# Attention denominators: the sum over keys made once and added by VectorE, with the start of the stage and two lists rearranged

### Which function is being tuned?

```python
xn = layernorm(x)
# attention; qn, kn: normalised queries and keys, vN = [1, v] / N
kv_mod = einsum('bhni,bhnj,bhne->bhije', kn, kn, vN)
kv     = einsum('bhnd,bhne->bhde', kn, vN)
y = 0.5 * einsum('bhni,bhnj,bhije->bhne', qn, qn, kv_mod) \
    + scale**2 * einsum('bhnd,bhde->bhne', qn, kv) + scale**4 * sum(vN)
y_norm, y = y[..., :1], y[..., 1:]
y = y / y_norm                       # the denominator: one per row and head
x = x + gnn(xn, src, dst) + (y @ Wproj.T + bproj)
# experts
logits = layernorm(x) @ gate_w + gate_b
idx, prb = argmax and its softmax probability
x = x + expert[idx](layernorm(x)) * prb     # capacity-limited
```

### What was edited?

- gram_rows no longer starts each of its two groups with a matmul of ones64 by s_two (the sum over keys, as a high and a low part, spread over rows). That matmul runs once, ahead of the first pair; VectorE copies its result to s_row. For each pair VectorE adds s_row to what gram_rows left in p_dp, and then multiplies by the queries; before, it multiplied straight from p_dp.
- In ScalarE's list the routing's exponential (rex) moves from behind the fourth square to behind the eviction turned_f.
- alr_table is written tile by tile in the first stage, on the same queue as the table, and no longer in one transfer at that stage's end. The fills of the slots go to the end of each tile's list. The constants of the attention stage are brought in over tiles 44 to 47 (the selections in three parts) in place of all at tile 45, and the copy of the selections is one tile later.
- scaled(1, 1), high(1, 1) and low(1, 1), the second pair's queries, are made ahead of the first step.
- s_two takes memory that is later y_t's; s_row is new.

```diff
@@ -293,7 +293,7 @@
         s_met = [sem("met_dve"), sem("met_pool")]
         s_acc0 = sem("s_acc0")
         b_ini, b_src, b_sel = sem("b_ini"), sem("b_src"), sem("b_sel")
-        BRING = 45
+        BRING = 44
         XT0 = 2 * PT
         KK = 3
 
@@ -341,23 +341,23 @@
             sp.wait_ge(s_init, 2)
 
             def step(t, u, div):
+                if inside(t + 6, TILES):
+                    sp.wait_ge(s_x[u], (div(0, 2) + 3) * 16)
+                    sp.dma_start(x_all[:, t + 6, :], x_v[:, t + 6, :]).then_inc(s_x[u], 16)
+                if isinstance(t, int) and BRING <= t < BRING + 4:
+                    sp.wait_ge(s_prep, 10)
+                    sp.wait_ge(s_whi, 5)
+                    bring(sp, t - BRING)
+                if inside(t - 1, TILES):
+                    sp.wait_ge(s_xt, t)
+                    sp.dma_start(table_v[:, t - 1, :], t_st[:, 1 - u, :]).then_inc(s_tst[1 - u], 16)
+                    sp.wait_ge(s_alr, t)
+                    sp.dma_start(alr_v[:, t - 1, :], alr[:, t - 1, :]).then_inc(s_zero, 16)
                 if inside(t, FILLS_A):
                     sp.dma_start(slots[bass.ds(t * BLANK, BLANK), :].rearrange("(p i) d -> p i d", i=BI_A),
                                  blank[:]).then_inc(s_zero, 16)
-                if inside(t + 6, TILES):
-                    sp.wait_ge(s_x[u], (div(0, 2) + 3) * 16)
-                    sp.dma_start(x_all[:, t + 6, :], x_v[:, t + 6, :]).then_inc(s_x[u], 16)
-                if isinstance(t, int) and t == BRING:
-                    sp.wait_ge(s_prep, 10)
-                    sp.wait_ge(s_whi, 5)
-                    bring(sp)
-                if inside(t - 1, TILES):
-                    sp.wait_ge(s_xt, t)
-                    sp.dma_start(table_v[:, t - 1, :], t_st[:, 1 - u, :]).then_inc(s_tst[1 - u], 16)
             run(sp, 0, TILES + 1, step)
-            sp.wait_ge(s_alr, TILES)
-            sp.dma_start(alr_v, alr[:]).then_inc(s_zero, 16)
-            sp.wait_ge(s_zero, 16 * (FILLS_A + 1))
+            sp.wait_ge(s_zero, 16 * (FILLS_A + TILES))
             sp.wait_ge(s_tst[0], 16 * TILES // 2)
             sp.wait_ge(s_tst[1], 16 * TILES // 2)
 
@@ -447,8 +447,8 @@
                     act.wait_ge(s_ssm, t + 1)
                     wait(act, s_qn, t - 1)
                     act.activation(norm[:, u, :], ssm[:, u, :], ACT.Sqrt).then_inc(s_norm, 1)
-                if isinstance(t, int) and t == BRING + 2:
-                    act.wait_ge(b_src, 16)
+                if isinstance(t, int) and t == BRING + 4:
+                    act.wait_ge(b_src, 48)
                     act.activation(sel[:].rearrange("p s m -> p (s m)"), sel_raw, ACT.Copy).then_inc(b_sel, 1)
                 if inside(t + 2, TILES):
                     act.wait_ge(s_tp, t + 3)
@@ -679,11 +679,13 @@
         row = sb("row", [PT, 4, 2, RW])
         rows = sb("rows", [PT, 2, 2, TW])
         rec_T = sb("rec_T", [128, 2, G, NP])
+        with ExitStack() as lead:
+            s_two = lead.enter_context(nc.sbuf_tensor("s_two", [128, D], F32R))
         y_t = sb("y_t", [128, 2, G, NP])
         prod = sb("prod", [PT, 2, GH, GD])
         half = sb("half", [PT, 2, 2, GD])
         tmp = sb("tmp", [PT, 2, GD])
-        s_two = sb("s_two", [128, D], F32R)
+        s_row = sb("s_row", [PT, D])
         lg = sb("lg", [PT, 2, 4, E])
         lgb, rd, rex, rw = (sb(n, [PT, 2, E]) for n in ("lgb", "rd", "rex", "rw"))
         pm = sb("pm", [PT, 2, E])
@@ -749,13 +751,16 @@
 
             return 0 if inside(j - 2, PAIR_N) else 2, 4 if inside(j - 3, PAIR_N) else 2
 
-        def bring(sp):
-
-            sp.dma_start(sel_raw, pair_sel).then_inc(b_src, 16)
-            sp.dma_start(wproj[:], wprojT.rearrange("(g p) n -> p g n", p=128)).then_inc(b_ld, 16)
-            sp.dma_start(bproj_t[:], bproj.partition_broadcast(PT)).then_inc(b_ld, 16)
-            sp.dma_start(gate_t[:], gate_w.rearrange("(k p) n -> p k n", p=128)).then_inc(b_ld, 16)
-            sp.dma_start(gateb_t[:], gate_b.partition_broadcast(PT)).then_inc(b_ld, 16)
+        def bring(sp, n):
+
+            if n < 3:
+                part = slice(n * 512, (n + 1) * 512)
+                sp.dma_start(sel_raw[:, part], pair_sel[:, part]).then_inc(b_src, 16)
+            else:
+                sp.dma_start(wproj[:], wprojT.rearrange("(g p) n -> p g n", p=128)).then_inc(b_ld, 16)
+                sp.dma_start(bproj_t[:], bproj.partition_broadcast(PT)).then_inc(b_ld, 16)
+                sp.dma_start(gate_t[:], gate_w.rearrange("(k p) n -> p k n", p=128)).then_inc(b_ld, 16)
+                sp.dma_start(gateb_t[:], gate_b.partition_broadcast(PT)).then_inc(b_ld, 16)
 
         def sync_b(sp):
 
@@ -775,7 +780,7 @@
             pool.wait_ge(b_ini, 6)
             pool.wait_ge(s_tst[0], 16 * TILES // 2)
             pool.wait_ge(s_tst[1], 16 * TILES // 2)
-            pool.wait_ge(s_zero, 16 * (FILLS_A + 1))
+            pool.wait_ge(s_zero, 16 * (FILLS_A + TILES))
 
             def step(j, r, div):
                 p = r % 2
@@ -868,12 +873,6 @@
                     turned(j, p, 1)
                     square(j, p, 2)
                     square(j, p, 3)
-                if isinstance(j, int) and j == 0:
-                    high(1, 1)
-                if inside(j - 3, PAIR_N):
-                    act.wait_ge(s_rd, j - 2)
-                    wait(act, s_gt, j - 3)
-                    act.activation(rex[:], rd[:], ACT.Exp).then_inc(s_rex, 1)
                 if nxt:
                     turned(j + 1, 1 - p, 0)
                 if main:
@@ -885,6 +884,10 @@
                                    ACT.Copy).then_inc(s_recE, 1)
                 if nxt:
                     turned_f(j + 1, 1 - p)
+                if inside(j - 3, PAIR_N):
+                    act.wait_ge(s_rd, j - 2)
+                    wait(act, s_gt, j - 3)
+                    act.activation(rex[:], rd[:], ACT.Exp).then_inc(s_rex, 1)
                 if main:
                     act.wait_ge(s_gs, j + 1)
                     wait(act, s_gp, j)
@@ -917,8 +920,9 @@
             act.activation(coef[:, 1, :, :].rearrange("p c m -> p (c m)"), p_y[1][:, :], ACT.Copy,
                            scale=0.5).then_inc(s_acc, 1)
             act.wait_ge(s_two_s, 1)
-            act.wait_ge(s_zero, 16 * (FILLS_A + 1))
+            act.wait_ge(s_zero, 16 * (FILLS_A + TILES))
             act.activation(s_two[:], p_dp[:, 0:D], ACT.Copy).then_inc(s_two_d, 1)
+            high(1, 1)
             run(act, 0, PAIR_N + 3, step)
 
         def turn_first(pe):
@@ -1001,13 +1005,12 @@
                 if isinstance(j, int) and j == 0:
                     pe.wait_ge(s_two_d, 2)
                     pe.wait_ge(s_fin, FIN_C5)
+                    pe.matmul(p_dp[0:PT, 0:D], ones64[:], s_two[:], start=True, stop=True).then_inc(s_two_s, 1)
+                    pe.wait_ge(s_two_d, 3)
                 for u in range(2):
-                    pe.matmul(p_dp[0:PT, u * D:(u + 1) * D], ones64[:], s_two[:], start=True, stop=False,
-                              skip_group_check=True)
                     for g in range(G):
                         mm = pe.matmul(p_dp[0:PT, u * D + g * 128:u * D + (g + 1) * 128],
-                                       q_fT[:, p, g, u * PT:(u + 1) * PT], gram[:, g, :], start=False, stop=True,
-                                       skip_group_check=True)
+                                       q_fT[:, p, g, u * PT:(u + 1) * PT], gram[:, g, :], start=True, stop=True)
                 mm.then_inc(s_gram, 1)
 
             def spread_rec(j):
@@ -1234,20 +1237,26 @@
                     for u in range(2):
                         dve.bn_aggr(row[:, (r - 2) % 4, u, MEAN:VAR + 1], st2[:, u, :]).then_inc(s_mv2, 1)
                 if inside(j, PAIR_N):
+                    if isinstance(j, int) and j == 0:
+                        dve.wait_ge(s_two_s, 2)
+                        dve.tensor_copy(s_row[:], p_dp[0:PT, 0:D]).then_inc(s_two_d, 1)
+                        dve.wait_ge(s_two_d, 3)
                     dve.wait_ge(s_gram, j + 1)
                     wait(dve, s_recT, j)
-                    dve.tensor_tensor(qg[:], p_dp[0:PT, :].rearrange("p (h d) -> p h d", d=HD),
-                                      q_st[:, p, :].rearrange("p (h d) -> p h d", d=HD), ALU.mult).then_inc(s_qg, 1)
+                    dve.tensor_tensor(qg[:].rearrange("p (t h) d -> p t (h d)", t=2),
+                                      p_dp[0:PT, :].rearrange("p (t d) -> p t d", t=2),
+                                      s_row[:].unsqueeze(1).to_broadcast([PT, 2, D]), ALU.add).then_inc(s_red, 1)
+                    dve.wait_ge(s_red, 2 * j + 1)
+                    dve.tensor_tensor(qg[:], qg[:], q_st[:, p, :].rearrange("p (h d) -> p h d", d=HD),
+                                      ALU.mult).then_inc(s_qg, 1)
                     dve.wait_ge(s_qg, j + 1)
                     dve.tensor_reduce(den[:], qg[:], AX_X, ALU.add).then_inc(s_red, 1)
```

(7 more changed lines are left out.)

### What did one profiled run look like?

One profiled execution on the slowest core, in us unless ns is written; L12 is line 12 of the kernel. 1 busy time (PEld: TensorE's weight loads), 2 busy tenths in 40 slices (PEclk: granted clock), 3 DMA queues, 4 the chain that ended last, 5 costly groups with the idle time before them and its releaser, 6 DMA issues. The chain is left out here.

```text
span 1174.9 us, 29557 instructions
## 1 busy us (share of the span) xinstructions
PE 1084.2 (92%) x9881; PEld 837.2 (71%) x9881; DVE 849.6 (72%) x2235; ACT 727.7 (62%) x1513; POOL 617.8 (53%) x612
## 2 busy tenths in 40 slices
PE   5999999999859999999999999349999999999992
PEld 4677666666636777666676666339989998899992
DVE  5999999999636777777777777435676767777753
ACT  4665666666447767777667766136676666667662
POOL 4888888788555666666666664300124223222323
PEclk8999999999979999999999999669999999999997
DMA  4222222223211122211112114131233223332200
GB/s 118 74 73 72 72 73 72 72 72 98 40 20 28 45 49 55 52 43 51 50 49 53 42 40 149 42 98 48 70 95 90 80 72 93 95 79 72 73 15 16
DMA packets 72195, 76.43 MB, mean 65 GB/s; under 512 B 30030, under 2 KB 59343, under 8 KB 72006
## 3 DMA queue, kind: packets, MB, share of 16 engines
q1 hardware_dynamic: 44800, 55.90, 16.2%
q0 software_dynamic: 26896, 19.11, 7.0%
q10 hardware_dynamic: 432, 0.57, 0.2%
HBM read 42.29 MB, written 35.80 MB: 66 GB/s over the span
## 5 line engine op out<-in xcount | busy, mean ns | idle before, releaser
L1506 POOL DMA_INDIRECT out<-res,token x64 | 98.3, 1536 | 307.1 <-DVE res L1679 292.5
L838 ACT ACTIVATE sq<-p_sel 128x1000 f32<-128x1000 f32 x200 | 201.9, 1011 | 71.0 <-PE p_sel L959 70.6
L391 POOL TENSOR_TENSOR feat<-qk_ext 125x544 f32<-125x544 f32 x150 | 179.0, 1223 | 27.5 <-ACT qk_ext L420 27.2
L1624 DVE TENSOR_TENSOR h_lo<-h,h_hi 128x492 fp32r<-128x492 f32 x128 | 84.8, 666 | 98.2 <-ACT h_hi L1532 97.7
L1603 PE MATMUL p_o<-w_hi,h_hi 128*123 128x256 f32 x512 | 146.2, 286 | 1.2 <-DVE h_lo L1624 1.2
L1603 PE MATMUL p_o<-w_hi,h_lo 128*123 128x256 f32 x512 | 143.8, 281 | 0.0
L1603 PE MATMUL p_o<-w_lo,h_hi 128*123 128x256 f32 x512 | 143.7, 281 | 0.0
L1528 ACT ACTIVATE h<-p_h,b_now 128x492 f32<-128x492 f32 x128 | 85.1, 665 | 75.1 <-PE p_h L1580 67.3
L576 DVE TENSOR_TENSOR feat<-p_k,qk_ext 125x2176 f32<-125x2176 f32 x50 | 121.2, 2424 | 10.3 <-ACT qk_ext L420 6.1
L975 PE MATMUL p_y<-sq,coef 128*32 128x250 f32 x1600 | 106.4, 384 | 2.4 <-ACT sq L838 2.1
L552 PE MATMUL p_acc<-feat,v 125*32 125x512 f32 x800 | 105.1, 599 | 2.0 <-POOL kv L398 2.0
(11 more groups left out here) (228 smaller groups left out, 2777.4 us busy)
## 6 DMA issues: line engine op xcount, KB each, us to landing
q_all<-in_w SPq DMA_DIRECT2D x16, 1024.0 KB, 9.7
slots<-blank SPq DMA_DIRECT2D x48, 167.2 KB
slot_rows<-slots SPq DMA_DIRECT2D x16, 501.6 KB
table<-t_st SPq DMA_DIRECT2D x50, 127.0 KB
x_all<-in_x SPq DMA_DIRECT2D x50, 125.0 KB
out<-row SPq DMA_DIRECT2D x25, 250.0 KB
out<-res,token POOLq DMA_INDIRECT x64, 5.2
q_all<-in_b SPq DMA_DIRECT2D x1, 984.0 KB
```

Source lines behind the costliest of these rows:

```text
L391: pool.tensor_tensor(products(u, h, h + 1), held_k(u, h, h + 1), shifted_k(u, h, h + 1), ALU.mult).then_inc(s_kkp, 1)
L838: act.activation(sq[:, g, r:r + 2, 2 * h:2 * h + 2, :].rearrange("p r c n -> p r (c n)"), bank[:].rearrange("p (r n) -> p r n", r=2)[:, :, ...
L1506: pool.indirect_dma_start(out, bass.IndirectOffsetOnAxis(ap=token[:, (2 * p + b - 2) % 4, i:i + 1], axis=0), res[:, b, i, :], None, bounds ...
L1624: dve.tensor_tensor(h_lo[:, c % 4, :], h32[:, c % 4, :], h_hi[:, c % 4, :].bitcast(F32), ALU.subtract).then_inc(s_hlo, 1)
```

### What were the times without the change?

| | |
|---|---|
| median of 3 runs | 1177.01 us |
| the profiled execution's own time / its span | 1176.93 us / 1174.9 us |
| mean granted TensorE clock | 0.965 |
| PE busy | 1084.2 us (92%) |
| DVE busy | 849.6 us (72%) |
| ACT busy | 727.7 us (62%) |
| POOL busy | 617.8 us (53%) |
| DMA, mean | 65 GB/s |

### What did the forecast say?

The prediction took TensorE's list to set the attention stage's pace, VectorE's chain close behind, and one transfer to tie its start. It summed 1177 - 5 (start) + 0 (pairs) = 1172 us, range 1163 to 1180.

### Did it help?

Change in run time: +2.3%.

The changed kernel takes 1204.71 us (median of 4 runs, 1202.57 to 1205.23) against 1177.74 us for the kernel before on the same chip. The ratio is 1.023, with a 95% interval of 1.0216 to 1.0243: 27 us slower.

What follows compares the result with a forecast made beforehand.

Steps and rivals of the forecast that it cites:

- The start, -5 us: Start of the attention stage: ScalarE's 9.4 us and TensorE's 7.6 us waits nearly go, about 3 us given back; net -5 us.
- Written tile by tile, that table is in memory when the last tile ends: End of the first stage: alr_table is already written, so ScalarE's 9.4 us and TensorE's 7.6 us waits nearly go.
- The rival, that the fills' new place does it: First stage, from a follow-up's forecast: fills behind the table's store delay the stores; 327 us stays, total 1204 to 1212 us.
- 0 us a pair, between -0.4 and +0.4: Attention-stage pairs: VectorE takes back what TensorE gave; 0 us a pair, or -10 to +10 us over 25 pairs.
- VectorE's term: Attention-stage pairs: VectorE's chain gains one operation of 0.69 us, about 0.5 us of it hidden.
- The hidden half micro-second: Attention-stage pairs: small operation L1244, beside GpSimd's L786, would end at about the same time if begun 0.7 us later.
- the way by which the loss reaches TensorE: Attention-stage pairs: VectorE's chain goes on to the gather's exponential, the seventh square and a contraction; no separate size.
- TensorE's saving of 0.2 us a pair: Attention-stage pairs: TensorE loses two matmuls a pair; at most 0.4 us goes, 0.2 us likely since loads overlap.
- The routing's exponential later in ScalarE's list: Attention-stage pairs: ScalarE no longer stands 1.35 us at rex; no separate term in the sum.
- The strongest way to the slower side: Attention-stage pairs: VectorE's chain becomes the pace, 0.5 us a pair, 12 us, total 1184 us; slower by over 0.2%: 0.19.

### Why was the prediction wrong?

1172 us was forecast, with 1163 to 1180 us as the range; 1204.7 us was measured.

**The main cause is two costs, each shown by putting its part back.** Writing alr_table tile by tile sends 125 packets of 16 bytes a tile through the queue that also carries the loads and the table's stores; with it in one transfer again the first stage was 21.9 us shorter and the kernel took 1189.1 us. Adding the sum on VectorE made VectorE stand longer behind GpSimd's addition of a bias; with the sum put back in the matmuls as well the kernel took 11.4 us less, 1177.7 us, the time of before. By stages the changed kernel lost 17.3 us in the first stage and 20.6 us over the 24 later pairs of the attention stage, and won 3.9 us at that stage's start and 5.5 us in its first pair.

**The start, -5 us: near, by its own mark.** TensorE's wait for the coefficients and the sum fell from 7.6 us to 1.7 us, and the start up to the first matmul of the denominators is 3.9 us shorter. But the second pair's queries, made ahead, were counted as a cost alone. In the kernel before TensorE stood 3.0 us for them in the first pair, which is now 5.5 us shorter; that gain has no term in the sum.

**"Written tile by tile, that table is in memory when the last tile ends", at no price: this step failed.** The transfers were counted at their gain alone. In the first stage of the kernel before, SyncE stood 0.9 us at the issue of a fill, 1.8 us at a store and 2.2 us at a load (medians, 100 to 300 us), with a list of three transfers that filled the tile's 5.9 us: its queue had nothing left. (While the queue has room an issue is short: with alr_table in one transfer the fills and the table's stores took SyncE 0.24 to 0.26 us each from 40 to 100 us, and 1.1 and 1.4 us in the median from 100 us on.) With the small packets in it a tile takes mostly 6.0 to 7.2 us. When each tile's transfer carried one row, with as many transfers as in the changed kernel, the last projection came at 306.7 us; with 125 rows it came at 327.8 us. So the price is the packets', not the issue's. The rival, that the fills' new place does it, falls: with the fills first again the last projection came at 341.5 us, with alr_table in one transfer and the fills in their new place at 305.9 us.

The Trainium skill's DMA: Bandwidth & Descriptors, section "Why a DMA increments its semaphore by 16 and not by 1", says that a transfer issued from SyncE is split over the largest number of engines up to 16 that divides the slowest dimension of both its sides; for 125 partitions that would be 5, and for the 82 of a fill it would be 2. The trace agrees: while a table store ran alone the queue used 31.1% of 16 engines, which is 5.0, and while a fill ran alone 13.1%, which is 2.1. If the fills' two engines are among the five of the rest, each of them has 41 packets of a fill and 50 of a load and a store a tile; at 0.088 and 0.049 us a packet, as in these two stretches (2.2 us for 50 packets, two at a time; 0.5 us for 51, five at a time), that is about 6 us (an estimate), the whole of the 5.9 us tile. No run here shows which engines a transfer used, and none changes the shape of the fills.

**"0 us a pair, between -0.4 and +0.4": wrong, the size of VectorE's term.** It was priced at one more operation of 0.69 us, 0.5 us of it hidden where a small operation already stood behind GpSimd's addition of a bias. Measured, the later pairs take 0.9 us more each, and VectorE's chain grew by 1.5 us: 0.69 us for the addition, 0.56 us because the multiplication takes 1.25 us instead of 0.69 us, and 0.26 us more at the small operation. The hidden half micro-second never came: what was missed is that GpSimd's addition follows VectorE (its list runs on from the gather weights that VectorE makes), so it moved back along with the chain and met it again. And the multiplication, which had read PSUM and SBUF, now reads SBUF twice and can be blocked too: in the timeline it took 2.38 us where GpSimd's addition ran beside it. The forecast named the way by which the loss reaches TensorE (the gather's exponential, the square behind it, a contraction), and the trace shows it: 12.2 us of waits for that square from 420 to 720 us, none before. That TensorE's saving of 0.2 us a pair would balance it was wrong.

That it is the blocking and not the added work is what narrowing GpSimd's addition from 256 to 8 columns speaks for: the multiplication fell to 0.71 us, the small operation to 0.18 us, and the later pairs to 15.9 us each, against 16.0 us before and 16.9 us in the changed kernel, with the added operation in place. That edit also shortens GpSimd's own list by 1.0 us a pair, which no run takes apart from it.

The Trainium skill's SBUF — State Buffer, section "Who interferes with whom", gives the rule: VectorE and GpSimd share a pair of ports under an exclusive lock, which a VectorE instruction with two SBUF inputs needs against a GpSimd instruction that reads SBUF, as do tensor_scalar and copy in a two-port mode, while one with at most one SBUF input outside those modes does not. The trace agrees: beside GpSimd's addition the multiplication from PSUM keeps its 0.69 us before, the one from SBUF takes up to 2.38 us, and the small operation ends with GpSimd's.

**The routing's exponential later in ScalarE's list: right that it removes ScalarE's wait, but it won nothing that the runs show.** The wait ahead of it, 22.6 us from 420 to 720 us, is gone. With it in its new place and both other parts put back the 24 later pairs take 377.9 us against 369.6 us before, and the small operation behind GpSimd's addition 1.22 us against 0.54 us. So of the changed kernel's 20.6 us in these pairs some 11 us are the sum's (390.2 us with it on VectorE, 379.0 us with it back in the matmuls), and about 8 us come from what is left. The exponential's new place is the suspect, and was not tested alone.

**The strongest way to the slower side** was named as VectorE's chain becoming the pace, at 12 us over the pairs. That chain is the way the loss took and about the size of the sum's share, but it was held to be the less likely case, at 0.5 us a pair where 0.9 us were measured, and it was summed against the 5 us of the start with no loss in the first stage.

Still open: the first stage with 125 rows a tile ended at 327.8, 334.1 and 340.9 us in three kernels that have the same instructions there (the last two ran on one chip), while each kernel's total repeated within 6 us. Without the small packets it ended between 305.9 and 310.5 us in four kernels. The spread came with them, and it shows in the fills: their packets took 100, 102 and 112 ns in the mean in these three (150 to 290 us), and 93 ns in each of the four. What lengthens them no run shows.

### What carries over to other kernels?

Before a transfer is cut into many small ones to take it off the path at a stage's end, look at how long the issuing engine stands at each issue: where the queue fills the iteration already, even 2 KB more in 125 packets costs every iteration. Look also at the queue's share while one transfer runs alone: 22% of 16 engines looks idle, but a fill used only two of them. Before an operand moves from PSUM to SBUF, or an operation is added to VectorE, look at what GpSimd runs beside it: the multiplication of two SBUF inputs kept its bare 0.7 us beside GpSimd's gather issues, and not beside GpSimd's addition. A stall that two engines share in a loop can move along with the work, as this one did, and then hides nothing. And read each stage by itself: the run with the sum put back had the changed kernel's total, and yet had won 12.7 us in one stage and lost 13.1 us in another; the run with both parts put back had the total of before, with 8.3 us lost over the later pairs and won elsewhere.

### What was not expected of the hardware?

- 125 packets of 16 bytes a tile, 2 KB beside 419 KB of other transfers, cost 21 us over 50 tiles; the same transfer with one row costs less than 1 us (306.7 us against 305.9 us without it).
- A fill of 82 rows kept two DMA engines at work (13.1% of 16), a store of 125 rows five (31.1%): a mean share of 22% went with a queue that SyncE had to stand for.
- Being first did not help the multiplication: begun at 548.40, it ended at 550.78, 0.57 us behind GpSimd's addition, which began at 548.92 and ended at 550.21. Beside the 8-column addition, begun 0.53 us ahead of it, it took 0.69 us.
- The first stage's length differs by 13 us between kernels whose instructions differ only in a later stage.
